# Cross attention of a perceiver layer: queries of two token tiles at a time, in three fp32r products, and one wide step of context queries

### Which function is being tuned?

```python
# cross attention: H = 16 heads, rotated queries of 192, keys and values shared by the heads
q_hk = (hidden_q @ Wq.T).reshape(Bv, Sv, H, K)
q_big = jnp.einsum('bshk,hkq->bshq', q_hk, w_kc_q)
q_big = _apply_rope(q_big, sin_q[None, :, None, :], cos_q[None, :, None, :])
kv_r = _apply_rope(kv_c, sin_k[None], cos_k[None])
q_r = jnp.einsum('bshq,hqr->bhsr', q_big, W_qr)
k_r = jnp.einsum('bld,hdr->bhlr', kv_r, W_kr)
scores = jnp.einsum('bhsr,bhlr->bhsl', q_r, k_r)
attn = jax.nn.softmax(scores, axis=-1)
ctx_c = jnp.einsum('bhsl,bld->bhsd', attn, kv_r)
ctx = jnp.einsum('bhsd,hkd->bhsk', ctx_c, w_kc_kv).transpose(0, 2, 1, 3).reshape(Bv, Sv, H * K)
return ctx @ Wo.T

x = x + _L0_xattn_ref(_layernorm(x, axis=-1), ctx_512, ...)
x = x + _L0_attn_ref(_layernorm(x, axis=-1), ...)     # self attention, 32 heads
x = x + _L0_ffn_ref(_layernorm(x, axis=-1), ...)      # gated feed forward, 1024 wide
```

### What does the change do?

- The queries `QB` are projected for two tiles (256 tokens) at once by `product`: for each chunk of 128 queries, two depth chunks times three fp32r products. The work of one head pair and two tiles is spread over two steps, chunk 0 in the even step and chunks 1 and 2 in the odd one. `A` gets a rest `A[1]`, made by VectorE from the fold's PSUM, and the normed tokens are split into `hU` by ScalarE and GpSimd once for every two tiles.
- The rope works on 256 columns in even steps and 512 in odd ones. Context queries `QT` are made for 256 tokens in even steps alone, between the transposed reciprocals `RB` and the values; ScalarE copies them out in odd steps.
- The queries run two to three tiles ahead of the scores: the first two tiles' come before the loop, and the last two tiles have none to make. Scores alternate between two pairs of PSUM banks in the last two tiles.
- Keys and rows have semaphores of their own and are loaded separately; the keys are summed one batch further ahead. The rounding of the self attention's weights moves from the first tile (POOL) and the last tile (DVE) to the last two tiles, and their raw values are loaded when the last queries are made.

```diff
-        A = carve(KD, XP, CH * P)
+        A = [rplace(a0, KD, XP, CH * P), rplace(ARENA, KD, XP, CH * P)]
+        top[0] += KD * XP * CH * P
...
         def QB(i):
-            return ps[:, i, 0:CH * P]
+            return ps[:, 1, :] if i else ps[:, 0, 0:FT]
         def SC(t, p):
-            return ps[:, 0:2, 0:L] if is_tile(t, NT - 1) and p % 2 else ps[:, 2:4, 0:L]
+            late = is_tile(t, NT - 1) or is_tile(t, NT - 2)
+            return ps[:, 0:2, 0:L] if late and p % 2 else ps[:, 2:4, 0:L]
         TR = ps[:, 4:6, 0:(LC + 1) * P]
-        QT = ps[:, 6, :]
+        QT = ps[:, 6, 0:FT]
+        OPX = ps[:, 6, FT:FT + D]
...
         def x_tiles(eng, step):
-            for p in range(XP):
-                step(0, p, True, True, False, 0)
-            with eng.Fori(0, NT // 2 - 1) as h:
-                for par in (1, 0):
+            for t in range(4):
+                for p in range(XP):
+                    step(t, p, True, True, t > 0, t, t // 2)
+            with eng.Fori(0, 2) as h:
+                for tp in range(4):
                     for p in range(XP):
-                        step(2 * h + 2 - par, p, True, True, True, par)
-            for p in range(XP):
-                step(NT - 1, p, False, True, True, 1)
...
+            load_keys(60, 0)
+            load_rows(59, 1)
+            sp.wait_ge(qb_done, XP * NT)
             sp.dma_start(WQS, a["qS"]).then_inc(ld_s, 16)
-            with sp.Fori(1, 32) as j:
-                load_kv(2 * j, 0, 2 * j - 1)
-                load_kv(2 * j + 1, 1, 2 * j)
+            load_keys(61, 1)
...
+                        pool.wait_ge(rope_mul, n + 17)
+                        cols = slice(FT, CH * FT) if i else slice(0, FT)
+                        nc.gpsimd.tensor_tensor(m1[:, u, cols], m1[:, u, cols], m2[:, cols], ALU.add).then_inc(rope_added, 1)
...
+                if is_tile(t, NT - 2) and p in (2, 3, 5, 6, 7) or is_tile(t, NT - 1) and p == 0:
+                    k = (2, 3, 5, 6, 7, 8).index(p if t < NT - 1 else 8)
+                    if k == 0:
+                        pool.wait_ge(qt_done, 64)
+                    if k == 2:
                         pool.wait_ge(ld_s, 16)
-                    nc.gpsimd.tensor_copy(w_part(0, p - 1), w_raw(p - 1)).then_inc(w_hi, 1)
...
+                if i and (has_q or is_tile(t, NT - 2) and p == 1) and not (is_tile(t, -2) and p == 1):
+                    act.wait_ge(qt_done, 4 * t + (p - 1) // 2 + 8)
+                    nc.scalar.copy(q_part(p, tp), QT.rearrange("p (b s) -> p b s", b=2 * BT)).then_inc(q_ready, 1)
...
+            def split_x_hi(d, par):
+                nc.scalar.copy(hU[par][:, 0], hnT[:, :, bass.ds(d * FT, FT)]).then_inc(x_hi, 1)
...
-                        pe.wait_ge(kz_roped, 4 * t + p // 2 + 1)
-                    if is_tile(t, NT - 1) and p:
-                        pe.wait_ge(exp_done, 2 * n - 2)
+                    b, half = x_item(p)
+                    if tp % 2 == 0:
+                        pe.wait_ge(q_ready, 4 * t + 4 * half + 4)
+                    if half == 0:
+                        pe.wait_ge(kz_roped, 4 * t + b + 1)
+                    if is_tile(t, NT - 2) and p == 1:
                         pe.wait_ge(rope_mul, XP * NT)
-                    else:
-                        at_least(pe, exp_done, 2 * n)
+                    at_least(pe, exp_done, 2 * n - 2 if is_tile(t, NT - 1) or is_tile(t, NT - 2) and p else 2 * n)
                     for e in range(2):
                         rows = slice(64 * e, 64 * e + 64)
-                        last = nc.tensor.matmul(SC(t, p)[:, e], xq[rows, par, p % 2, p // 2], KT[rows, p // 2],
+                        last = nc.tensor.matmul(SC(t, p)[:, e], xq[rows, tp // 2, half, 4 * (tp % 2) + b], KT[rows, b],
                                                 start=True, stop=True)
                     last.then_inc(sc_done, 1)
-                def context_queries():
-                    if (p and has_q) or (not p and has_a):
-                        pe.wait_ge(rope_added, n + 8)
-                        at_least(pe, q_ready, n + 7)
-                        if p == 2 and has_prev:
-                            pe.wait_ge(op_evac, t)
-                        for c, e in ((0, 0), (1, 1), (2, 0), (2, 1)):
-                            last = nc.tensor.matmul(QT[64 * e:64 * e + 64, 0:P], SM[:, (p + 7) % 8, c, 64 * e:64 * e + 64],
-                                                    m1[:, 1 - i, c * P:(c + 1) * P], start=c < 2, stop=c == 2)
-                        last.then_inc(qt_done, 1)
                 if has_q:
-                    at_least(pe, rope_mul, n + 7)
-                    if is_tile(t, -1):
-                        pe.wait_ge(fold_evac, 4 * p + 4)
-                        pe.wait_ge(lnT_evac, 1)
-                for c in range(CH):
-                    if p == 0 and c == 2:
-                        context_queries()
-                    if has_q:
-                        tok = bass.ds((t + 1) * P, P)
+                    j = 4 * (tp % 2) + p // 2
+                    at_least(pe, rope_mul, n + 15)
+                    if isinstance(t, int) and t < 0:
+                        if i == 0:
+                            pe.wait_ge(fold_evac, 4 * j + 4)
+                            pe.wait_ge(fold_lo, 2 * j + 2)
+                            pe.wait_ge(x_lo, 1)
+                    elif tp % 2 == 0 and p == 0:
+                        pe.wait_ge(x_lo, d + 2)
+                    x = hU[1 - tp // 2]
+                    for c in (1, 2) if i else (0,):
                         cols = slice(c * P, (c + 1) * P)
-                        for kc in range(KD):
-                            last = nc.tensor.matmul(QB(i)[:, cols], A[:, kc, p, cols], hnT[:, kc, tok],
-                                                    start=kc == 0, stop=kc == KD - 1)
-                if has_q:
+                        last = product(QB(i)[:, (c - i) * FT:(c - i + 1) * FT],
+                                       [(A[0][:, kc, j, cols], A[1][:, kc, j, cols]) for kc in range(KD)],
+                                       [(x[:, 0, kc], x[:, 1, kc]) for kc in range(KD)])
                     last.then_inc(qb_done, 1)
                 if p == 2 and has_prev:
                     pe.wait_ge(cx_evac, 8 * t)
-                    pe.wait_ge(q_ready, n + 7 if has_q else XP * NT)
+                    pe.wait_ge(q_ready, 4 * t + 8 if not isinstance(t, int) else min(64, 4 * t + 8))
                     for pr in range(XP):
-                        last = nc.tensor.matmul(QT[:, 0:D], ctxT[:, pr], W2[:, pr], start=pr == 0, stop=pr == XP - 1)
+                        last = nc.tensor.matmul(OPX, ctxT[:, pr], W2[:, pr], start=pr == 0, stop=pr == XP - 1)
...
-                if p:
-                    context_queries()
+                if i == 0 and (has_q or is_tile(t, NT - 2) and p == 0) and not (is_tile(t, -2) and p == 0):
+                    j = (4 * (tp % 2) + p // 2 + 7) % 8
+                    pe.wait_ge(rope_added, n + 16)
+                    at_least(pe, q_ready, 4 * t + p // 2 + 7)
+                    if p == 2 and has_prev:
+                        pe.wait_ge(op_evac, t)
+                    for c, e in ((0, 0), (1, 1), (2, 0), (2, 1)):
+                        last = nc.tensor.matmul(QT[64 * e:64 * e + 64], SM[:, j, c, 64 * e:64 * e + 64],
+                                                m1[:, 1 - p // 2 % 2, c * FT:(c + 1) * FT], start=c < 2, stop=c == 2)
+                    last.then_inc(qt_done, 1)
                 if values:
                     pe.wait_ge(tr_evac, n - 1)
-                    if p % 2 == 0:
...
+                    dve.wait_ge(qb_done, n + 17)
+                    at_least(dve, rope_added, n + 15)
+                    u = p // 2 % 2
+                    if i == 0:
+                        at_least(dve, qt_done, 4 * t + p // 2 + 7)
+                    cols, cs, m = (slice(FT, CH * FT), slice(1, CH), CH - 1) if i else (slice(0, FT), slice(0, 1), 1)
+                    q, r1v, r2v = (v.rearrange("p (c b s) -> p c b s", c=m, b=2 * BT)
+                                   for v in (QB(i), m1[:, u, cols], m2[:, cols]))
+                    cos = XCOS[:, cs].unsqueeze(2).to_broadcast([P, m, 2 * BT, 32])
+                    sin = XSIN[:, cs].unsqueeze(2).to_broadcast([P, m, 2 * BT, 32])
                     nc.vector.tensor_tensor(r1v, q, cos, ALU.mult)
                     nc.vector.tensor_tensor(r2v[0:64], q[64:128], sin[0:64], ALU.mult)
...
+                if is_tile(t, NT - 2) and p >= 4:
+                    w_rest(p - 4)
+                if is_tile(t, NT - 1) and p < 2:
+                    w_rest(p + 4)
...
+                for kc in range(KD):
+                    dve.wait_ge(fold_evac, 4 * p + kc + 1)
+                    nc.vector.tensor_tensor(A[1][:, kc, p, :], fold_out(4 * p + kc, CH * P), A[0][:, kc, p, :],
+                                            ALU.subtract).then_inc(fold_lo, 1)
```

(153 more changed lines are left out.)

33 lines of the change are left out of this document (6 added, 27 removed).

### What did one profiled run look like?

One profiled execution on the slowest core, in us unless ns is written; L12 is line 12 of the kernel. 1 busy time (PEld: TensorE's weight loads), 2 busy tenths in 40 slices (PEclk: granted clock), 3 DMA queues, 4 the chain that ended last, 5 costly groups with the idle time before them and its releaser, 6 DMA issues. The chain is left out here.

```text
span 1202.1 us, 31291 instructions
## 1 busy us (share of the span) xinstructions
PE 1152.7 (96%) x10592; PEld 968.5 (81%) x10592; DVE 890.6 (74%) x1996; ACT 587.0 (49%) x1785; POOL 623.5 (52%) x764
## 2 busy tenths in 40 slices
PE   7999999999999999999998799999999999789998
PEld 6868878888787887888876688878878888689998
DVE  5466878778787787877875897778777788556774
ACT  3444444444444444444454566666766667612221
POOL 0277656566565665656664665545554546312221
PEclk9999999999999999999998999999999999899999
DMA  9512111121111111121121300000000000000000
GB/s 346 190 54 72 54 55 52 54 70 53 54 53 58 66 53 54 53 63 60 53 68 39 140 2 1 1 2 2 1 2 1 2 1 1 1 2 18 17 17 19
DMA packets 26535, 57.23 MB, mean 48 GB/s; under 512 B 3136, under 2 KB 7616, under 8 KB 24768
## 3 DMA queue, kind: packets, MB, share of 16 engines
q1 hardware_dynamic: 26432, 55.96, 14.3%
HBM read 53.86 MB, written 2.10 MB: 47 GB/s over the span
## 5 line engine op out<-in xcount | busy, mean ns | idle before, releaser
L806 PE MATMUL ps<-rounded 128*128 128x256 f32 (+1 forms) x992 | 292.9, 295 | 6.3 <-issue 2.9
L807 PE MATMUL ps<-rounded 128*128 128x256 f32 (+1 forms) x992 | 283.1, 285 | 0.0
L808 PE MATMUL ps<-rounded 128*128 128x256 f32 (+1 forms) x992 | 283.0, 285 | 0.0
L513 POOL TENSOR_TENSOR words<-words 128x384 f32<-128x384 f32 x128 | 132.1, 1032 | 219.6 <-DVE words L1232 218.9
L647 ACT ACTIVATE words<-ps,words 128x257 f32<-128x257 f32 x256 | 119.5, 472 | 212.3 <-DVE words L1215 212.3
L868 PEld LDWEIGHTS ps<-words 128*128 128x128 f32 x1536 | 182.5, 192 | 42.6 <-issue 32.9
L806 PEld LDWEIGHTS ps<-rounded 128*128 128x128 f32 x992 | 187.6, 189 | 34.8 <-issue 31.1
L868 PE MATMUL ps<-words 128*128 (+1 forms) x1536 | 209.1, 284 | 0.0
L808 PEld LDWEIGHTS ps<-rounded 128*128 128x128 f32 x992 | 188.1, 190 | 1.5
L807 PEld LDWEIGHTS ps<-rounded 128*128 128x128 f32 x992 | 188.0, 189 | 1.4
L737 ACT COPY words<-ps 32x256 f32<-32x256 f32 x256 | 93.0, 363 | 59.2 <-PE ps L1018 56.9
(11 more groups left out here) (110 smaller groups left out, 2323.3 us busy)
## 6 DMA issues: line engine op xcount, KB each, us to landing
words<-in_kvT SPq DMA_DIRECT2D x64, 257.0 KB, 2.7
words<-in_kvn SPq DMA_DIRECT2D x64, 256.0 KB, 2.9
words<-in_pairs SPq DMA_DIRECT2D x8, 1024.0 KB, 7.0
words<-in_x SPq DMA_DIRECT2D x2, 1024.0 KB, 9.5
words<-in_qS SPq DMA_DIRECT2D x1, 2048.0 KB, 9.5
words<-in_gu SPq DMA_DIRECT2D x2, 1024.0 KB, 9.2
words<-in_oS SPq DMA_DIRECT2D x1, 2048.0 KB, 7.8
out<-words SPq DMA_DIRECT2D x8, 256.0 KB, 2.1
```

The lines of the kernel that those rows point to most:

```text
L513: nc.gpsimd.tensor_tensor(m1[:, i], m1[:, i], m2[:, i], ALU.add).then_inc(rope_added, 1)
L806: nc.tensor.matmul(o, wh, xh, start=first and j == 0, stop=False)
L807: nc.tensor.matmul(o, wh, xl, start=False, stop=False)
L808: ins = nc.tensor.matmul(o, wl, xh, start=False, stop=last and j == n - 1)
```

### What were the times without the change?

| | before |
|---|---|
| time, median of 3 (range) | 1203.85 us (1203.25 to 1203.86) |
| profiled execution: its time, its span | 1203.85 us, 1202.1 us |
| busy, share of the span: PE / DVE / ACT / POOL | 96% / 74% / 49% / 52% |
| rope products L1227 (DVE, 128x384) | x128, mean 554 ns |
| maximum of the scores L1215 (DVE) | x128, mean 684 ns |
| sum of the rope products L513 (POOL, 128x384) | x128, mean 1032 ns |
| rounding of weights L613 (POOL) | x64, mean 477 ns |

### Faster or slower?

The edit cost 0.91% of the run time.

The kernel after takes 1213.59 us (median of 4, 1212.29 to 1218.77), beside 1203.86 us before on the same chip: a ratio of 1.0091, interval 1.0068 to 1.0115. It is 0.9% slower, where 1165 us was forecast. The profiled execution has a span of 1211.2 us.

What follows compares the result with a forecast made beforehand. The prediction took TensorE as the limit of the cross attention (busy 276.5 of 280 us). 59 us saved there and 20 us given back (15 stall, 3 last two tiles, 2 start) made 1203.85 - 59 + 20 = 1165 us, between 1147 and 1188.

Steps and rivals of the forecast that it cites:

- The start, put at 2 us: Fold stage before the loop: the rests of A and the splits there give back 2 us.
- All 64 head pairs and tile pairs: Cross attention: 0.93 us saved for each of 64, 59 us in all, if TensorE stays the limit.
- 3 us of loss: Last two tiles: no projections cover the softmax chain and GpSimd takes the rounding of weights, 3 us given back.
- TensorE's saving, put at 0.93 us: Cross attention, one head pair and two tiles: projection 2.88 to 2.11 us, context queries 1.18 to about 1.02.
- The stall behind VectorE, put at 1 us a tile and 15 us in all: Steps 3 to 5 of a tile, with the layer norm: VectorE falls behind a shortened TensorE step, 15 us.
- The rival that the prediction named: Wide context queries: odd projection's chain makes each over 1 us late, 64 waits eat the gain, about 1208; slower given 0.04.

### Why was the prediction wrong?

The prediction was 1165 us, in a range of 1147 to 1188; the kernel takes 1213.6 us, 10 us more than before. Its frame was right: TensorE sets the pace in the tiles, its work falls, and VectorE, whose work doesn't, gives some of it back. Its sum failed first at the start of the kernel, and then in three smaller terms.

**The start, put at 2 us, costs 18.3 us.** This is the main cause of the outcome. The prediction priced only the rests of A and the splits. But the queries of two tiles instead of one are now made before the first scores, between the folds of the weights, and there TensorE is the limit too: in the five head pairs from 30.09 us on it has no idle time, as it had none in those of the kernel before. The window (stretch, us, busy of PE, PEld, DVE, ACT and POOL, granted clock, DMA share, GB/s):

```profile
30.09:64.74 34.65, 34.65 (x282) 28.82 (x281) 26.11 (x51) 14.16 (x35) 10.78 (x11) 1.00 0.37 125
```

The timeline of TensorE shows the cost by two folds that follow one another, of before and then of after (the first row of each belongs to the folds of the fourth pair, the second to those of the fifth):

```profile
27.09 0.49 PE L932 MATMUL ps<-words 128*128 128x128 f32 x2
...
32.80 0.49 PE L932 MATMUL ps<-words 128*128 128x128 f32 x2
```
```profile
30.09 0.38 PE L987 MATMUL ps<-words 128*128 128x128 f32 x2
...
37.02 0.38 PE L987 MATMUL ps<-words 128*128 128x128 f32 x2
```

Each head pair takes 6.93 us instead of 5.71. The fourth pair starts 3.0 us later (30.09 against 27.09); part of this is the granted clock, 0.85 from 7 us to there, behind a wait of 5.04 us, against 0.92 before. The five pairs from there add 6.1 us, and the last stretch, which holds two pairs' queries instead of one and a wait of 2.8 us for GpSimd's sum, grows from 9.1 to 16.8 us: the first scores come at 81.6 instead of 64.7 us. Between the scores and the first maximum VectorE waits 3.2 us, in both kernels, for GpSimd's work on the keys, which stands behind the sum for the last queries; with this the first maximum comes 18.3 us later.

With two of the three terms left out in the start, 11 us of products, the first maximum came 9.4 us earlier (76.4 us), which shows that TensorE's work there counts nearly in full. (The time of that kernel did not fall: the granted clock was lower in code that had not changed, 0.967 against 0.980 on the mean.) VectorE's rests are not the cause: without them the fourth pair started 0.3 us earlier, since TensorE then waited for VectorE's normed tokens, and the first maximum came at 86.7 us, behind a stretch at a lower granted clock.

**All 64 head pairs and tile pairs were counted alike, as work saved at the loop's rate, but one tile's queries only moved from the loop to the start.** The last two tiles no longer make queries and are 6.3 us shorter, where the prediction took 3 us of loss. Their gain is a third of what the start costs. In the loop a tile's queries overlap with the softmax chain. Without them TensorE has 12.7 us less to do in the last two tiles, but the stretch is only 6.3 us shorter, since the chain and the other engines still need their time (TensorE is busy 49.2 of 60.2 us there). Before the loop that chain has not begun, and nothing hides them.

**TensorE's saving, put at 0.93 us for a head pair and two tiles, is 0.56 us.** Its busy time in two tiles fell from 73.64 to 69.18 us, over eight head pairs. The projection was priced by nine products in the middle of a long run, 0.117 us each. Here every step begins a run anew and its first product takes 0.22 to 0.23 us, so two runs take 2.34 us and not 2.11. And the old context queries were read from the one step in eight in which they split the projection, at 0.59 us; in the others they take 0.49. The new ones take 0.89 us and not 1.02. By these rows the saving is 0.54 + 0.09 = 0.63 us, near the 0.56 of the busy time. The Trainium skill, "FP8 and Floating Point Precision", section "TensorE Precision Notes", says that a true fp32 product makes four passes through the array; the trace agrees (an fp32 product of 128 columns takes two records of 0.12 us, 0.24 us, and an fp32r one of 256 columns 0.117, a quarter per column).

**The stall behind VectorE, put at 1 us a tile and 15 us in all, is larger by half and its place was right.** TensorE's idle time grew by 1.6 us a tile (4.36 against 1.16 us in two), 22 us over fourteen tiles. The longest waits of the tiles are for the layer norm and for the reading of the context, both on VectorE (12.8 and 8.8 us in 13 tiles). The timeline of VectorE in step 4 of a tile of after shows how:

```profile
435.27 0.29 DVE L1265 TENSOR_TENSOR words<-ps,words 128x128 f32<-128x128 f32 x1
435.48 0.68 DVE L1270 TENSOR_REDUCE words<-ps 128x2 f32<-128x514 f32 x1
436.08 1.04 DVE L1181 SCALAR_TENSOR_TENSOR words<-words 128x1 f32<-128x1 f32 x1
437.04 0.41 DVE L1284 TENSOR_TENSOR words<-ps,words 128x256 f32<-128x256 f32 x1
...
439.74 1.09 DVE L1184 SCALAR_TENSOR_TENSOR words<-words 128x1 f32<-128x1 f32 x1 [0.15 <-DVE words L1181]
440.75 0.28 DVE L1265 TENSOR_TENSOR words<-ps,words 128x128 f32<-128x128 f32 x1
```

From one reading of the context (L1265) to the next pass 5.48 us, and TensorE, which may not overwrite the bank of the reciprocals before the second, sits idle up to 0.7 us a tile behind it. Two of the layer norm's small operations (L1181 and L1184) take 1.04 and 1.09 us here, where their medians are 0.22 and 0.16 us. The timeline of GpSimd beside it:

```profile
436.01 1.10 POOL L526 TENSOR_TENSOR words<-words 128x514 f32<-128x514 f32 x1
...
439.54 1.27 POOL L531 TENSOR_TENSOR words<-words 128x512 f32<-128x512 f32 x1
```

Each long one begins while GpSimd multiplies keys or rows by their tables, and ends within 0.03 us of it. The same holds for all 26 long ones of these two lines between 120 and 600 us, two a tile; the other 52 are short, and none of them begins during such a multiplication. The kernel before has 26 long ones too, behind the same work of GpSimd. So about 1.7 us of VectorE's lateness in a tile is time in which its small operations last as long as GpSimd's; no run moved GpSimd's work away to test it.

Leaving out the six small operations of the layer norm in each tile took 22 us off the kernel after (1191.3 us) and shortened its tiles by 1.5 us each. The same edit took 12 us off the kernel before (1190.4 us), so VectorE's lateness was there already and the change made it dearer. Where the new loop of four tiles starts over, TensorE runs nothing for 2.8 us; with two falls of the granted clock near it, three tiles take 6.2 us more than ordinary ones. The prediction had nothing for that.

Together: the fourteen tiles give 3.3 us instead of 38 (56 times 0.93, less 14 of stall). TensorE's saving in them is 31 us (56 times 0.56), and 22 us of stall and the 6.2 us of the three tiles go off it, which leaves 3 us. The last two tiles give 6.3 us, the start takes 18.3 and the rest of the kernel 0.4. The rival that the prediction named, a context query held up by the chain over the rope and GpSimd's sum in every head pair, named a time (1208 us) nearer to the measured one, but it is not what happened: none of TensorE's four large waits between 128.8 and 600 us is for that sum. What decides the outcome is told by the two kernels with the shortened layer norm: there the tiles of the new order are 1.45 us shorter (35.3 against 36.7 us), and both kernels take 1190 to 1191 us, because the first maximum comes at 86.9 against 67.4 us and what follows the last one takes 2.5 us longer.

The first and last maximum of those two kernels, the changed one first:

```profile
L1273 DVE TENSOR_REDUCE words<-ps x128: 673/683/695, 86.9 to 637.8; 128x2 f32<-128x514 f32 x128
```
```profile
L1218 DVE TENSOR_REDUCE words<-ps x128: 673/683/694, 67.4 to 639.1; 128x2 f32<-128x514 f32 x128
```

Left open: why the kernel with one term in the start had a lower granted clock in unchanged code, so that its shorter start did not show in its time; what holds TensorE where the loop starts over; and what sets tile 14, the first of the last two.

### What carries over to other kernels?

When a pipeline is made to run one unit further ahead, price the longer start by its own rows: work that overlapped with a chain in the loop stands alone there, and the end gives back only what the chain doesn't need (18.3 us against 6.3 here). Price a run of products with its first one, and read the old cost in an ordinary step, not in the one that differs. Where an engine with 78% of the tile and an uneven load follows the limiting one, look at the steps where its extra work lies before counting on a shorter step.

### What did the runs show of the hardware?

- The first product of a run behind another kind of product took 0.22 to 0.23 us to the next start in the loop, where those behind it took 0.117 to 0.12 us. This held for fp32r of 256 columns in both kinds of steps (423.15 to 423.38 us in the even one shown).
- The granted clock fell to 0.53, near the lower level, right behind 2.8 us in which TensorE ran nothing, and was back at 1.00 by 381.8 us. Mean clocks lay between 0.967 and 0.994 among variants of the two kernels and went with several microseconds in unchanged code: from the last maximum on, 549.5 us in an execution with a mean of 0.980 and 563.3 us in one with 0.967.
- Small operations of VectorE (one column, ordinarily 0.16 to 0.22 us) took 0.9 to 1.1 us when they began during one of GpSimd's multiplications of 512 or 514 columns, and ended within 0.03 us of it: 26 of 26 between 120 and 600 us in the kernel after, and 26 of 26 in the kernel before. Behind shorter work of GpSimd they stayed short.
